# Attention scores from four narrow row groups instead of zero-expanded queries, and a new order around them

### Which function is being tuned?

```python
qm, km, vm = heads(x @ Wq + bq), heads(c @ Wk + bk), heads(c @ Wv + bv)   # 16 heads of 8; c is ctx, or x in m1
scores = einsum('bnlh,bnph->bnlp', qm, km) / sqrt(8)                      # m0 adds a mask of the keys
out = einsum('bnlp,bnph->bnlh', softmax(scores), vm)                      # m2 adds qm to it
x = layernorm(x + out @ Wo + bo)                                          # m2: two norms and gelu
```

### What was edited?

- Scores: `qz` and its mask are gone. ScalarE writes the queries once for each tile (`qT`), and each score matmul contracts over the 32 partitions of its head group. Groups 0 and 2 (banks a and b) are issued first, then groups 1 and 3 behind a wait on the first pair; one signal follows all of them.
- Values of m1: their matmul follows the queries and goes to bank x; ScalarE places them, no longer VectorE.
- Tile 1's second half goes through subtraction, exponential, transposes, copy and product in two pieces of four heads; VectorE copies one piece out, ScalarE the other. Tile 0's second half is copied by VectorE.
- Order on TensorE and ScalarE: both transposes of a tile follow each other, ScalarE's copies follow its exponentials, and the zero matmuls are placed anew.

```diff
 
-CLOCK = {"start": (5, 0), "x0T": (1, 1), "v0": (2, 2), "o0": (1, 1), "v2ctx": (3, 3), "xT": (1, 1), "q": (1, 1), "m0.o": (0, 2),
-         "m1.o": (0, 2), "m2.o": (0, 6), "oT": (1, 1), "m0.w": (1, 5), "m1.w": (1, 5), "v1": (4, 1), "o1": (1, 1), "w1": (1, 1),
-         "zT": (1, 1), "m2.w": (0, 4), "x6T": (1, 1), "y": (3, 3), "s": (4, 0), "att0": (0, 0), "m2.y": (5, 0), "lb": (6, 0)}
+CLOCK = {"start": (5, 0), "x0T": (1, 1), "v0": (2, 2), "o0": (1, 1), "v2ctx": (3, 3), "xT": (1, 1), "m0.o": (0, 0),
+         "m1.o": (0, 0), "m2.o": (0, 6), "oT": (2, 0), "m0.w": (1, 5), "m1.w": (1, 5), "v1": (4, 1), "o1": (1, 1), "w1": (1, 1),
+         "zT": (1, 1), "m2.w": (0, 4), "x6T": (1, 1), "y": (3, 3), "s": (0, 4), "m2.y": (5, 0), "lb": (6, 0)}
...
+def in_quarters(i, hb):
+
+    return i == 1 and hb == 1
+
+
+def by_head(i, hb):
+
+    return i == 0 and hb == 0
+
...
@@ -456,11 +445,9 @@
                 pe.wait_ge(*act_did[i].after(f"m{m}.xT"))
                 project(at_bank("x", i, P), f"m{m}q", xT[:, i]).then_inc(*pe_did[i].done(f"m{m}.q"))
                 if m == 1:
-                    project(at_bank("c", i), "m1k", xT[:, i])
-                    values_of(at_bank("c", i, P), "m1v", xT[:, i]).then_inc(*pe_did[i].done("m1.kv"))
+                    project(at_bank("c", i), "m1k", xT[:, i]).then_inc(*pe_did[i].done("m1.k"))
                 if m == 2:
                     mm(at_bank("c", i), xT[:, i], weight("m2q"), start=True, stop=True).then_inc(*pe_did[i].done("m2.qt"))
-                keep_clock("q", i)
                 if m == 0:
                     pe.wait_ge(masked, 4)
                     pe.wait_ge(*dve_did[i].after("vctx"))
@@ -470,25 +457,55 @@
                             mm(banks["ab"[hb]][i][at, :], first_row16[:], amask[:, i, at].unsqueeze(1).broadcast_to([P, HEADS // 2, SEQ]),
                                start=True, stop=False, skip_group_check=True)
                 yield
-                pe.wait_ge(*(act_did if q_by_scalar(m, i) else dve_did)[i].after(f"m{m}.q"))
+
+                def score(groups, step):
+
+                    for g in groups:
+                        rows = slice(32 * g, 32 * g + 32)
+                        for b in range(PAIR):
+                            at = slice(b * SEQ, (b + 1) * SEQ)
+                            last = mm(at_bank("ab"[g // 2], i, g % 2 * 256, 256)[at], qT[rows, i, at], kbd[m][rows, i, :, at],
+                                      start=m > 0, stop=m > 0 or g % 2 == 1, skip_group_check=m == 0)
+                    last.then_inc(*pe_did[i].done(f"m{m}.{step}"))
+
+                if m == 1:
+                    pe.wait_ge(*act_did[i].after("m1.q"))
+                    values_of(at_bank("x", i, 3 * P), "m1v", xT[:, i]).then_inc(*pe_did[i].done("m1.v"))
+                if i:
+                    yield
+                pe.wait_ge(*act_did[i].after(f"m{m}.q"))
                 pe.wait_ge(*(dve_did[i].after("m1.kbd") if m == 1 else pool_did[i].after(f"k{m}")))
-                for g in range(GROUPS):
-                    for b in range(PAIR):
-                        at = slice(b * SEQ, (b + 1) * SEQ)
-                        out = at_bank("ab"[g // 2], i, g % 2 * 256, 256)[at]
-                        last = mm(out, qz[:, i, g, at], kbd[m][:, i, :, at], start=m > 0, stop=m > 0 or g % 2 == 1, skip_group_check=m == 0)
-                    if g % 2:
-                        last.then_inc(*pe_did[i].done(f"m{m}.s{g // 2}"))
-                yield
+                score((0, 2), "sA")
+                if i == 0:
+                    yield
+                pe.wait_ge(*pe_did[i].after(f"m{m}.sA"))
+                score((1, 3), "s")
+                if i:
+                    if m != 1:
+                        pe.wait_ge(*dve_did[i].after("m2.qt" if m else "v2ctx"))
+                    keep_clock("s", i, "c")
+                yield
+
                 def transposed(hb):
-                    pe.wait_ge(*act_did[i].after(f"m{m}.p{hb}"))
+
+                    pe.wait_ge(*act_did[i].after(f"m{m}.p{hb}a" if in_quarters(i, hb) else f"m{m}.p{hb}"))
                     for j in range(4):
-                        last = transpose(at_bank("ca"[hb], i, j * P), probs[:, i, hb, j * P:(j + 1) * P])
+                        if in_quarters(i, hb) and j == 2:
+                            pe.wait_ge(*act_did[i].after(f"m{m}.p1"))
+                        last = transpose(at_bank("c", 0, j * P) if in_quarters(i, hb) and j > 1 else at_bank("ca"[hb], i, j * P),
+                                         probs[:, i, hb, j * P:(j + 1) * P])
+                        if in_quarters(i, hb) and j == 1:
+                            last.then_inc(*pe_did[i].done(f"m{m}.pT1a"))
                     last.then_inc(*pe_did[i].done(f"m{m}.pT{hb}"))
                 def attend(hb):
-                    pe.wait_ge(*(dve_did if hb and not pt1_by_scalar(m, i) else act_did)[i].after(f"m{m}.pt{hb}"))
+                    if hb == 0:
+                        pe.wait_ge(*act_did[i].after(f"m{m}.pt0"))
+                    else:
+                        pe.wait_ge(*dve_did[i].after(f"m{m}.pt1a" if in_quarters(i, hb) else f"m{m}.pt1"))
                     for j in range(4):
+                        if in_quarters(i, hb) and j == 2:
+                            pe.wait_ge(*act_did[i].after(f"m{m}.pt1b"))
                         for b in range(PAIR):
                             last = mm(at_bank("b", i, (4 * hb + j) * 2 * VW, 2 * VW)[64 * b:64 * b + 64], pt[:, i, hb, j * P + b * SEQ:j * P + (b + 1) * SEQ],
                                       vpad[m][:, i, b, 4 * hb + j].rearrange("p u w -> p (u w)"), start=True, stop=True)
@@ -496,23 +513,17 @@
                         last.then_inc(*pe_did[i].done(f"m{m}.o"))
                         keep_clock(f"m{m}.o", i)
-
                 transposed(0)
+                transposed(1)
                 if i == 0:
-
-                    keep_clock("s", i, "x")
                     for j in range(TILES):
                         with_bias(at_bank("x", j, 2 * P), f"m{m}o")
                         if m < 2:
                             mm(at_bank("x", j, 2 * P), xT[:, j], kc[:, K_ID:K_ID + P], start=False, stop=False)
-                else:
-                    yield
-                transposed(1)
-                yield
-                attend(0)
-                keep_clock("att0", i, "c")
-                if i == 0:
-                    yield
+                    attend(0)
+                yield
+                if i:
+                    attend(0)
                 attend(1)
                 yield
                 pe.wait_ge(*dve_did[i].after("la" if m == 2 else f"m{m}.o"))
@@ -662,41 +673,43 @@
...
             def mha(i, m):
                 copied(i, f"m{m}.xT", xT[:, i], at_bank("x", i))
                 yield
-                if q_by_scalar(m, i):
-                    act.wait_ge(*pe_did[i].after(f"m{m}.q"))
-                    act.wait_ge(rotated, 3)
-                    for g in range(GROUPS):
-                        at = slice(32 * g, 32 * g + 32)
-                        last = go(qz[at, i, g], at_bank("x", i, P)[at], ACT.Identity, bias=qcol[at, m:m + 1], scale=MHA_SCALE)
-                    last.then_inc(*act_did[i].done(f"m{m}.q"))
-                yield
+                act.wait_ge(*pe_did[i].after(f"m{m}.q"))
+                act.wait_ge(rotated, 3)
+                go(qT[:, i], at_bank("x", i, P), ACT.Identity, bias=qcol[:, m:m + 1], scale=MHA_SCALE).then_inc(*act_did[i].done(f"m{m}.q"))
+                yield
+                if m == 1:
+                    act.wait_ge(*pe_did[i].after("m1.v"))
+                    for u in range(2):
+                        at = slice(64 * u, 64 * u + 64)
+                        last = go(vpad[1][at, i, :, :, u, 0:HD], at_bank("x", i, 3 * P)[at].rearrange("p (b j d) -> p b j d", b=PAIR, d=HD), ACT.Copy)
+                    last.then_inc(*act_did[i].done("m1.v"))
+                    yield
                 def exp(hb):
                     if by_head(i, hb):
                         act.wait_ge(*dve_did[i].after(f"m{m}.mx{hb}"))
                         for h in range(HEADS // 2):
                             last = go(probs[:, i, hb, h * SEQ:(h + 1) * SEQ], scores(i, hb)[:, h], ACT.Exp, bias=mx[:, i, hb, h:h + 1])
+                    elif in_quarters(i, hb):
+                        act.wait_ge(*dve_did[i].after(f"m{m}.sc{hb}a"))
+                        go(probs[:, i, hb, 0:256], probs[:, i, hb, 0:256], ACT.Exp).then_inc(*act_did[i].done(f"m{m}.p{hb}a"))
+                        act.wait_ge(*dve_did[i].after(f"m{m}.sc{hb}"))
+                        last = go(probs[:, i, hb, 256:512], probs[:, i, hb, 256:512], ACT.Exp)
                     else:
                         act.wait_ge(*dve_did[i].after(f"m{m}.sc{hb}"))
                         last = go(probs[:, i, hb], probs[:, i, hb], ACT.Exp)
                     last.then_inc(*act_did[i].done(f"m{m}.p{hb}"))
-
                 exp(0)
                 exp(1)
```

(96 more changed lines are left out.)

### What does the profiler show before the change?

One profiled execution on the slowest core, in us unless ns is written; L12 is line 12 of the kernel. 1 busy time (PEld: TensorE's weight loads), 2 busy tenths in 40 slices (PEclk: granted clock), 3 DMA queues, 4 the chain that ended last, 5 costly groups with the idle time before them and its releaser, 6 DMA issues.

```text
span 138.1 us, 3235 instructions; the slowest of 8 cores (135.9 to 138.1 us)
## 1 busy us (share of the span) xinstructions
PE 120.7 (87%) x1151; PEld 85.1 (62%) x1151; DVE 89.7 (65%) x272; ACT 72.5 (52%) x211; POOL 74.9 (54%) x107
## 2 busy tenths in 40 slices
PE   6199999999999789999995999999995969999940
PEld 1077544687566568878771768766782428888920
DVE  0053786754472896576868694466848868899773
ACT  3012424772443867987743867247781525765710
POOL 8200780309999968568689999200003331664733
PEclk9999999999999999999999999999999999988885
DMA  3999999999999998000000000000000000000001
GB/s 70 212 303 297 348 268 260 255 249 183 176 172 228 261 310 323 24 0 5 0 5 0 2 2 5 0 0 5 0 0 0 5 0 0 0 0 0 7 0 38
DMA packets 3343, 13.85 MB, mean 100 GB/s; under 512 B 504, under 2 KB 896, under 8 KB 2432
## 3 DMA queue, kind: packets, MB, share of 16 engines
q1 hardware_dynamic: 1744, 8.16, 18.2%
q0 software_dynamic: 1008, 3.67, 16.1%
q10 hardware_dynamic: 576, 1.81, 4.7%
HBM read 17.19 MB, written 0.13 MB: 125 GB/s over the span
## 4 chain that ended last, share of the span: by engine, by line
PE 60%; DVE 19%; issue 5%; ACT 5%; POOL 4%; DMA 4%; POOLq 1%; DVEq 0%; ACTq 0%
PE bank_a L378 5%; DMA head<-in_head 4%; PE bank_b L493 4%; PE bank_x L371 3%; PE bank_c L368 3%; PE bank_a L479 3%; PE bank_a L368 3%; POOL rstd L1165 3%; PE bank_b L479 3%; PE bank_x L372 2%; PE bank_x L373 2%; PE bank_a L405 2%; DVE stats L808 2%; PE bank_x L368 2%; PE bank_b L373 2%
## 5 line engine op out<-in xcount | busy, mean ns | idle before, releaser
L1156 POOL TENSOR_TENSOR wmix<-wmix 128x512 f16<-128x512 f32 x28 | 31.5, 1163 | 9.8 <-DMA wmix<-in_wmix 9.8
L1171 POOL TENSOR_TENSOR h<-h 128x256 f16<-128x256 f32 x40 | 26.9, 692 | 16.8 <-ACT h L785 9.6
L378 PE MATMUL bank_a<-idle 128*128 128x512 f16 x95 | 30.1, 399 | 1.2 <-DVE idle L1129 1.2
L1165 POOL TENSOR_TENSOR rstd<-ve,half 128x1 f32<-128x1 f32 x8 | 4.6, 571 | 23.8 <-DVE ve L818 23.7
L371 PE MATMUL bank_x<-wmix,h 128*128 128x128 f16 x80 | 15.6, 221 | 1.3 <-POOL h L1171 1.0
L373 PE MATMUL bank_x<-wmix,h 128*128 128x128 f16 x80 | 15.7, 222 | 0.0
L372 PE MATMUL bank_x<-wmix,h 128*128 128x128 f16 x80 | 15.6, 222 | 0.0
L378 PEld LDWEIGHTS bank_a<-idle 128*128 128x128 f16 x95 | 9.7, 110 | 7.2 <-DVE idle L1129 1.2
L371 PEld LDWEIGHTS bank_x<-wmix,h 128*128 128x128 f16 x80 | 7.9, 98 | 4.6 <-issue 3.7
L371 PE MATMUL bank_a<-x,wmix 128*128 128x256 f16 x32 | 9.0, 281 | 1.2 <-ACT h L761 1.2
L761 ACT ACTIVATE h<-bank_b,head 128x256 f16<-128x256 f32 x16 | 7.6, 475 | 4.4 <-PE bank_b L373 3.9
(11 more groups left out here) (223 smaller groups left out, 323.3 us busy)
## 6 DMA issues: line engine op xcount, KB each, us to landing
wmix<-in_wmix SPq DMA_DIRECT2D x7, 1024.0 KB, 17.2
wmix<-in_wmix POOLq DMA_DIRECT2D x7, 512.0 KB, 23.2
watt<-in_watt ACTq DMA_DIRECT2D x1, 900.0 KB, 16.3
watt<-in_watt ACTq DMA_DIRECT2D x1, 584.0 KB, 11.2
head<-in_head SPq DMA_DIRECT2D x1, 287.5 KB, 5.6
watt<-in_watt ACTq DMA_DIRECT2D x1, 256.0 KB, 6.1
watt<-in_watt SPq DMA_DIRECT2D x1, 256.0 KB, 9.4
cs<-in_ctx SPq DMA_DIRECT2D x1, 128.0 KB, 6.3
```

The source lines that it names most:

```text
L378: mm(banks[x][i][:], idle[:, 0:P], idle[:], start=True, stop=True)
L1156: g.tensor_tensor(wmix[:, 1, at], wmix32[:, at], wmix[:, 0, at], ALU.subtract).then_inc(*wmix_lo.done(n))
L1165: g.tensor_tensor(rstd[:, i], ve[:, i], half[:], ALU.pow).then_inc(*pool_did[i].done(name))
L1171: g.tensor_tensor(h16[:, n % HIDDEN, 1], h32[:, n % HIDDEN], h16[:, n % HIDDEN, 0], ALU.subtract).then_inc(*lo_by_pool.done(c))
```

### How fast was the old version?

| what | value |
|---|---|
| median of 3 runs | 140.19 us |
| the profiled execution | 140.09 us; its span on the slowest core 138.1 us (cores 135.9 to 138.1) |
| busy: TensorE / VectorE / ScalarE / GpSimd | 120.7 / 89.7 / 72.5 / 74.9 us |
| chain that ended last | TensorE 60%, VectorE 19%, issue 5%, ScalarE 5%, GpSimd 4%, DMA 4% |
| matmuls of zeros on bank a (L378) | 95, 30.1 us busy, 399 ns each |
| first of the two halves: m0 about 21 to 36 us, mixture 0 about 46 to 73 us | |
| second: m1 about 75 to 90 us, m2 about 91 to 113 us, mixture 1 to the end | |

### What was predicted before the run?

The attentions were taken as a relay between engines, not bound by one. Second and third attentions give 2.7 us, the first 0.6 us: 140.2 - 3.3 = 136.9 us, 8 times in 10 between 135.3 and 139.0 us.

### Faster or slower?

The changed kernel takes 145.92 us, median of 4 runs (143.84 to 149.3), against 140.31 us of the kernel before (139.85 to 140.54). By its two fast runs, 143.84 and 145.09 us (in one of the others a die was held back, and in the profiled one, 146.74 us, core 4 took 144.6 us where the others took 137.9 to 141.2), the ratio is 1.03, with a 95% interval of 1.0211 to 1.039: it is about 3% slower, where 136.9 us and a gain were forecast.

What follows compares the result with a forecast made beforehand.

Steps and rivals of the forecast that it cites:

- all on the path: Second and third attentions: their gains, 0.8 + 0.7 + 0.5 + 0.7 = 2.7 us, all shorten the kernel's time.
- a gain of 1.2 us was forecast: Third attention: 0.5 us from the queries' expansion becoming a ScalarE copy, plus 0.7 us at the tail.
- row groups run side by side: Attention scores: two narrow row groups run at once, all four ready about when one bank pair was before.
- 0.8 us was forecast: Front of the second attention: earlier key blocks, values off VectorE, no query copies; first maximum 0.8 us earlier.
- 0.5 us was forecast: Front of the third attention: VectorE's 0.75 us query expansion becomes a ScalarE copy, but maxima wait for all scores; 0.5 us.
- The 0.7 us between the first maximum and the products: Tail of second and third attentions: two pieces and copies shared by two engines end products 0.7 us earlier in each.
- 1.2 us would be gained in the first attention: First attention: a gain like those of the other attentions, 1.2 us, which mixture 0 can't use in full.
- 0.6 us of it kept: First attention into mixture 0: GpSimd splits until 48.09 us before its first low part, so only 0.6 us counts.
- The way to the other side: Attentions: strongest way to no gain, taking back all and ending at 141.0 us; slower by over 0.5% given 0.05.
- serial row groups: Attention scores: four groups one after another plus the new wait between pairs make maxima 1 us later in each attention.
- a lower clock by fewer zero matmuls: TensorE: fewer zero matmuls let its clock fall in one stretch; part of the case ending at 141.0 us.

### Why was the prediction wrong?

The forecast was 136.9 us. The changed kernel takes 145.92 us, median of 4 runs (143.84 to 149.3 us), and is about 3% slower than the kernel before (140.31 us) by its two lower runs, 143.84 and 145.09 us.

**The main cause, which the forecast did not have.** Behind the third attention come a norm, a GELU and another norm. The forecast counted the third attention's gain as "all on the path", and so took that stretch to be as long as before, only earlier. That step failed. The stretch grew by 5.11 us (10.16 to 15.27 us from tile 1's reciprocal to the first expert matmul, median of the cores), and the third attention and the stretch together by 3.67 us (24.32 to 27.99 us), where a gain of 1.2 us was forecast. The change makes VectorE's tile 0 yield once more ahead of its reciprocal, and so tile 0, which is finished first, is handled behind tile 1 at the GELU: on the slowest core its GELU ended at 108.29 us and its sum began at 111.05 us. With the old condition on that yield put back alone, attention and stretch together took 23.93 us and the kernel 139.74 us. With the unconditional yield put alone into the kernel before, that one took 145.14 us against 140.8 us. The line was in the diff and was read as a part of the new order of the copies; what it does to the next stage was not followed.

**Scores.** That row groups run side by side was right: eight matmuls in 0.69 us where a tile's eight took 1.95 us. What this gives ahead of the first maximum was priced too high. In the second attention 0.8 us was forecast and 0.36 us measured; tile 1's value matmuls stand in TensorE's order between tile 0's two pairs of row groups, which start 0.97 us apart. In the third, 0.5 us was forecast and the first maximum came 0.20 us later, as it waits for all scores; in the first attention it came 0.06 us later. The 0.7 us between the first maximum and the products was right (0.77 to 0.79 us). That the second attention gained 1.48 us as a whole, against 1.5, is luck: 0.33 us came behind the reciprocal, where the forecast had nothing and where two zero matmuls had stood ahead of tile 0's transpose. For the third, 0.5 + 0.7 us had been foretold and 1.44 us measured up to tile 1's reciprocal, but most of that is the costly yield's own doing: put alone into the kernel before, it brings that reciprocal 0.88 us sooner. With tile 0 back in its place, attention and stretch together gain only 0.39 us (24.32 to 23.93 us), as tile 1's second piece then waits for VectorE.

**The first attention and mixture 0.** The forecast said that 1.2 us would be gained in the first attention, and 0.6 us of it kept, as GpSimd splits weights until about 48 us and only then makes the first low part. The stage did gain 1.06 us, and GpSimd was the limit: on every core with full clock mixture 0 ended 25.0 to 25.2 us after the first low part, before and after. The step that failed is that hitting the limit costs only what is above it. Mixture 0 grew by 1.89 us, median, and by the stages' medians nothing of the first attention's gain was kept. On four of eight cores TensorE's clock fell at the wait (granted clock 0.53 and then 0.69 on core 0), mixture 0 ended 26.6 to 27.4 us after the first low part, and the stage took 29.9 to 32.3 us. With two of the splits moved behind the wait no core lost its clock there, and the kernel, with the tile order mended too, took 138.3 us.

**The way to the other side.** It was given as serial row groups and a lower clock by fewer zero matmuls, 141.0 us. The direction was met, but not by this: the row groups overlap, and the stretch behind the third attention takes 15.26 us on cores with the full clock too. In mixture 0 the clock did fall, but, with the zero matmuls still as few, on none of 8 cores once the splits no longer ran up to the first low part. Whether fewer zero matmuls make such a fall likelier at the wait stays open.

**The whole, once more.** By medians of the cores, from the third attention to mixture 1 1.2 us were to be gained and 3.67 us were lost; from the first attention to mixture 0's end 0.6 us were to be gained and about 0.7 us were lost; the second attention came out as forecast, by luck. The first of these is most of the miss, and it is one `yield`. A forecast that prices only the stages that a change means to speed up has no term for what it gives back.

### What carries over to other kernels?

Where generators fix the order of in-order engines, every yield is a part of the order of all later stages: when a diff adds or drops one, walk the tiles step by step to the next place where they meet, and see which of them comes first there and whether that is the one whose input is first. A stage that starts earlier than its slowest feeder is held to it; and on some cores TensorE comes out of the wait at half its clock. So look at what ends the idle time at the next stage's start before you count a gain of the stage ahead of it. And when a stage gains what was forecast, cut it into the forecast's own terms before you believe them.

### What was not expected of the hardware?

Eight float32 matmuls of 32 x 64 with 256 columns, from four row groups and both column halves and into four banks, ended 0.69 us after the first began, each record lasting 0.37 to 0.43 us.

The same program with the same wait behaves differently from core to core. Of 19 core executions in which GpSimd's first low part directly follows a split (16 in three kernels with the change, 3 in two without), 10 fell to the low clock there and 9 did not. With the same two waits, of 1.2 and 0.9 us, cores 2 and 6 of the changed kernel kept their clock and core 4 lost it. Why those 10 is open.

And a VectorE operation on 128 x 8 values, 0.23 us with GpSimd idle, took 0.50 to 1.02 us each time that GpSimd worked at a split, in all six profiles.
